# Relation sums of a fused graph-and-expert kernel, written to run on split operands from the fifth group on; weights stored in another shape; every engine's order laid out anew

## The chip, the cores and the metric

The kernel runs on one core of one Trainium2 chip. The metric is device time in microseconds (us) of one execution; the figure for a kernel is the median of its runs. Engines are named as the profile names them: PE is TensorE's matrix product (PEld its weight load), DVE is VectorE, ACT is ScalarE, POOL is GpSimd, and SPq is SyncE's queue, from which nearly all DMAs are issued.

## The reference, cut to what matters

Two residual blocks over 64 graphs of 128 nodes with 128 features. The first one is a gated graph convolution whose forward and backward relations (numbers 2 to 40) do not occur in this adjacency, so that relation 1 alone is left; the second is a mixture of six small experts of which each token takes two.

```python
h = x @ W.T;  g = h @ Wg.T
vals = (h + b) * sigmoid(g + bg)
out = einsum('bnm,bmd->bnd', (adj_t == 1), vals)      # the relation sum
x = x + relu(out)                                      # x from _layernorm(x) above
rh = relu(layernorm(x) @ router_w1 + router_b1)
weights = softmax(top_2(softmax(rh @ router_w2 + router_b2)))
h1 = relu(f @ w1[e] + b1[e]); h2 = relu(h1 @ w2[e] + b2[e]); o = h2 @ w3[e] + b3[e]
x = x + sum_e weights[e] * o                           # f = layernorm(x)
```

## The kernel before

The 64 graphs are worked in 16 groups G[0] to G[15] of four graphs, 512 tokens each; a "128x512" operation is one over a whole group. Each group passes these steps, and several groups are under way at once:

- Graph part: load X and the adjacency; layer norm (`statistics1`, `aggregate1`, `add_eps1` on DVE, `shifts1` on POOL, `normalise1` on ACT); `transpose_norm1` on PE; `norm1_high` (ACT) and `norm1_low` (DVE) split the result into a high and a low part; `gate_products` makes h and g for four graphs in 12 products of 256 columns; `gate_tanh` (ACT) and `values` (DVE) make `vals`; `find_edges` (POOL) makes `loop_edges`, the matrix adj == 1; `sum_edges` is the relation sum, four float32 products of 128x128, one per graph, into the PSUM bank `ps_a`; `residual1` (DVE) adds it to X.
- Router: a second layer norm, `transpose_norm2`, `norm2_high` and `norm2_low`, `router_layer`, `router_relu`, `router_low` (POOL), `logits`, and then 23 small DVE steps (`route`) that end in `turn_weights`. SyncE stores the turned weights to DRAM (`store_weights`, buffer `w_mem`) and reads them back spread over all partitions (`spread_weights`, one 512 KB read for each pair of experts, into `wb`); `w_rows` holds three split parts of them for the bias of the third layer.
- Experts: `first_layer`, `second_layer`, `third_layer` for six experts. Each is a `product` of three float32r matmuls of 512 columns (high by high, high by low, low by high), lines 2062, 2063 and 2065 of the profile. Between them ACT and DVE make the high and low parts (`first_relu`, `first_low`; `weigh`, which multiplies with `wb`, and `weighted_high`), and POOL makes the low part after the weighing (`weighted_low`, 1.29 us each). `transpose_output` and `residual2` end the group.

No scheduler runs: each engine's order is a written list of calls, with a loop `iteration(i)` over the middle groups, and semaphores hold the engines together. PE's two side banks `ps_a` and `ps_b` (together `ps_side`, also seen as `ps_hg`) are shared by transposes, gate products, relation sums and router; `bank_free` names the reader whose end frees a bank. At the start PE runs `idle_products`, products of zeros that nobody reads.

The helper that gives the routing its small PSUM slices is defined inside the kernel function, at line 217:

```python
        def narrow(k):
            return ps_route[:, 8 * LANES + k * GB:8 * LANES + (k + 1) * GB]
```

Of the kernel before, what the change touches and what calls it, by code (L numbers as in the profile page):

```python
# [5 lines left out]
F32 = mybir.dt.float32  # L6
# [19 lines left out]
BIAS_ROWS = 3 * EXPERTS  # L26
BLK = 32
LN_EPS = 1e-5
DMA = 16
# [21 lines left out]
def live(g):  # L51

    return not isinstance(g, int) or 0 <= g < GROUPS

# [36 lines left out]
def adj_ffn_kernel(nc, x, adj, w_fwd, w_bwd, w_loop, wg_fwd, wg_bwd, wg_loop, b_fwd, b_bwd, b_loop,  # L91
                   bg_fwd, bg_bwd, bg_loop, router_w1, router_b1, router_w2, router_b2,
                   expert_w1, expert_b1, expert_w2, expert_b2, expert_w3, expert_b3, out):
    with ExitStack() as ctx:
# [48 lines left out]
        loop_edges = sb("loop_edges", [P, 2, TOK])  # L143
# [14 lines left out]
        vals = sb("vals", [P, GB, P])  # L158
        xf_hi = sb("xf_hi", [P, 2, TOK], F32R)
# [21 lines left out]
        w_mem = nc.dram_tensor("w_mem", (2, 4, LANES, P), F32, kind="Internal").ap()  # L181
# [35 lines left out]
        def narrow(k):  # L217
# [18 lines left out]
        s_priority = sem("s_priority")  # L236
        s_b3_high = sem("s_b3_high")
        s_idle_in = sem("s_idle_in")
        s_router_zero = sem("s_router_zero")
# [37 lines left out]
        s_vals = sem("s_vals")  # L277
        s_edges = sem("s_edges")
# [15 lines left out]
        s_w_stored = sem("s_w_stored")  # L294
        s_wb = [sem(f"s_wb{n}") for n in range(PAIRS)]
# [26 lines left out]
        s_gen_mean = sem("s_gen_mean")  # L322
        s_gen_var = sem("s_gen_var")
# [14 lines left out]
        ROUTE_STEPS = ("z", "sum_z", "max", "shifted", "rank1", "best1", "first", "rest", "e2", "hit2", "sum",  # L338
                       "rank2", "best2", "rsum", "gap", "second", "diff", "both", "tilt", "w", "hi", "whole", "lo")
# [47 lines left out]
        def load_biases(sp):  # L387
            sp.dma_start(bias2[:, :], expert_b2.rearrange("e h -> h e")).then_inc(s_bias_loaded, DMA)
            sp.wait_ge(s_zeroed, 2)
            for n in range(3):  # L390
                sp.dma_start(raw_b3[n * EXPERTS:(n + 1) * EXPERTS], expert_b3).then_inc(s_bias_loaded, DMA)
# [8 lines left out]
        def sp_pipeline(sp, run):  # L400
# [23 lines left out]
            def store_weights(g):  # L424

                if live(g.k):
# [2306 lines left out]
```

## Time and profile before

| what | value |
|---|---|
| median of 3 runs | 322.21 us (320.91 to 323.6) |
| the profiled execution's own time | 320.83 us |
| its span, first to last instruction | 319.0 us |
| PE busy | 302.3 us (95%), 1578 matmuls |
| DVE / ACT / POOL busy | 271.5 / 229.5 / 219.8 us |
| granted TensorE clock, mean | 0.994 of full speed |

Busy time is the time in which at least one instruction of the engine ran. Matmuls overlap in the pipeline, so the distance from one start to the next says more than the length of one. A wait is put down to the instruction whose semaphore came last. The time lies 1.83 us above the span in the profiled execution.

### The profile page before, as it was taken

Reading aid. Unit: us, or ns where it says so; the run is one execution under the profiler, and the core shown is the slowest. Engines: PE = TensorE matmul, PEld = TensorE weight load, DVE = VectorE, ACT = ScalarE, POOL = GpSimd, SP = SyncE. Lnnn points to the kernel's source line nnn. Section 1 sums busy time; section 2 is a strip of 40 time slices with the busy share of each in tenths; the row PEclk is TensorE's granted clock in tenths of the full one; section 3 lists DMA queues with packets and bytes.
Section 4 is the critical chain, followed back from the end, with each engine's and each line's share of the span. In section 5 each row is a group of like instructions: output and inputs, shape, how many; then the busy total and the mean of one; then the engine's idle time right before and its main releaser. Section 6 shows DMA issues by size and latency. Waiting matters only on the chain.

```text
span 319.0 us, 6449 instructions
## 1 busy us (share of the span) xinstructions
PE 302.3 (95%) x1578; PEld 244.3 (77%) x1580; DVE 271.5 (85%) x983; ACT 229.5 (72%) x484; POOL 219.8 (69%) x261
## 2 busy tenths in 40 slices
PE   7989788999999999999999999999999999989993
PEld 3667557878688888888888888888888888776781
DVE  4677899997899999989899999999999798787763
ACT  1757876877787878696878878777877875664551
POOL 6644887686687777777688867797578677464660
PEclk9999999999999999999999999999999999999997
DMA  7910372415343352617253364427060611507512
GB/s 211 219 43 4 105 202 69 158 55 206 101 160 129 107 189 76 233 41 257 53 202 102 83 217 120 166 75 269 6 236 7 204 34 65 179 17 229 205 35 75
DMA packets 43706, 41.02 MB, mean 129 GB/s; under 512 B 10073, under 2 KB 37229, under 8 KB 43662
## 3 DMA queue, kind: packets, MB, share of 16 engines
q1 hardware_dynamic: 43076, 40.33, 39.9%
q8 instruction: 15, 0.25, 0.3%
q10 hardware_dynamic: 586, 0.20, 0.3%
q14 instruction: 29, 0.24, 0.2%
HBM read 35.54 MB, written 4.98 MB: 127 GB/s over the span
## 4 chain that ended last, share of the span: by engine, by line
PE 62%; DMA 7%; issue 5%; DVE 4%; SPq 2%; ACT 1%; POOL 1%; DVEq 0%; ACTq 0%
PE ps_l L2062 16%; PE ps_l L2065 15%; PE ps_l L2063 15%; DMA wb<-w_mem 5%; PE ps_side L2069 5%; PE ps_side L2116 3%; DMA w_mem<-w_turned 2%; PE ps_side L2106 1%; PE ps_side L2105 1%; PE ps_side L2104 1%; PE ps_route L2146 1%; SPq L436 1%; PE ps_l L2181 1%; PE ps_side L2062 1%; PE ps_side L2063 1%
## 5 line engine op out<-in xcount | busy, mean ns | idle before, releaser
L706 POOL TENSOR_TENSOR r_lo<-v,r_hi 128x512 fp32r<-128x512 f32 x94 | 121.0, 1293 | 36.4 <-ACT r_hi L956 36.2
L2062 PE MATMUL ps_l<-r_hi,w_hi 128*128 128x512 f32 x192 | 80.8, 421 | 2.3 <-DVE v L1486 2.2
L1486 DVE SCALAR_TENSOR_TENSOR v<-ps_l,minus_bias,wb 128x512 f32<-128x512 f32 x96 | 70.8, 739 | 10.1 <-issue 4.7
L2065 PE MATMUL ps_l<-r_lo,w_hi 128*128 128x512 f32 x192 | 75.6, 394 | 0.0
L2063 PE MATMUL ps_l<-r_hi,w_lo 128*128 128x512 f32 x192 | 75.5, 393 | 0.0
L948 ACT ACTIVATE r_hi<-ps_l 128x512 fp32r<-128x512 f32 x96 | 56.9, 596 | 25.6 <-PE ps_l L2065 24.4
L956 ACT ACTIVATE r_hi<-v 128x512 fp32r<-128x512 f32 x96 | 60.1, 627 | 17.3 <-DVE v L1486 14.5
L1476 DVE SCALAR_TENSOR_TENSOR r_lo<-ps_l,r_hi 128x512 fp32r<-128x512 f32 x96 | 65.1, 680 | 5.1 <-ACT r_hi L948 3.9
L874 ACT ACTIVATE xn<-X,shift,rstd 128x128 f32<-128x128 f32 x120 | 49.2, 481 | 0.6 <-POOL shift L673 0.3
L2062 PEld LDWEIGHTS ps_l<-r_hi,w_hi 128*128 128x128 f32 x192 | 36.2, 189 | 10.3 <-issue 4.8
L2065 PEld LDWEIGHTS ps_l<-r_lo,w_hi 128*128 128x128 f32 x192 | 36.0, 188 | 8.4
L2063 PEld LDWEIGHTS ps_l<-r_hi,w_lo 128*128 128x128 f32 x192 | 36.3, 189 | 5.4
L2062 PE MATMUL ps_l<-xf_hi,w_hi 128*128 128x512 f32 x96 | 39.2, 408 | 0.9 <-DVE r_lo L1476 0.9
L2065 PE MATMUL ps_l<-xf_lo,w_hi 128*128 128x512 f32 x96 | 37.8, 394 | 0.0
L2063 PE MATMUL ps_l<-xf_hi,w_lo 128*128 128x512 f32 x96 | 37.7, 393 | 0.0
L670 POOL TENSOR_TENSOR rstd<-var_eps,minus_half 128x4 f32<-128x4 f32 x32 | 33.2, 1038 | 0.7 <-DVE var_eps L1415 0.7
L699 POOL TENSOR_TENSOR router_h<-router_all,router_h 128x512 fp32r<-128x512 f32 x16 | 20.8, 1298 | 17.2 <-ACT router_all L929 17.2
L1377 DVE BATCH_NORM_STATS2 stats<-X 128x6 f32<-128x128 f32 x128 | 30.0, 280 | 2.9 <-DMA X<-in_x_dram 2.1
L667 POOL TENSOR_SCALAR minus_mean<-mean_var 128x4 f32<-128x4 f32 x32 | 7.3, 230 | 27.7 <-issue 19.3
L690 POOL TENSOR_SCALAR loop_edges<-adj_in 128x512 f32<-128x512 int32 x16 | 24.1, 1510 | 1.0 <-DVE xn L1430 1.0
L2062 PEld LDWEIGHTS ps_l<-xf_hi,w_hi 128*128 128x128 f32 x96 | 18.0, 188 | 5.5 <-issue 2.2
L2065 PEld LDWEIGHTS ps_l<-xf_lo,w_hi 128*128 128x128 f32 x96 | 18.0, 188 | 4.3
(137 smaller groups left out, 534.5 us busy)
## 6 DMA issues: line engine op xcount, KB each, us to landing
wb<-w_mem SPq DMA_DIRECT2D x48, 512.0 KB, 5.0
X<-in_x_dram SPq DMA_DIRECT2D x16, 256.0 KB, 3.3
adj_in<-in_adj_dram SPq DMA_DIRECT2D x16, 256.0 KB, 2.9
out_dram<-X SPq DMA_DIRECT2D x15, 256.0 KB, 2.5
raw_all<-in_L_ffn_expert_w_dram SPq DMA_DIRECT2D x3, 384.0 KB, 6.2
w_mem<-w_turned SPq DMA_DIRECT2D x64, 12.0 KB
w_rows<-w_mem SPq DMA_DIRECT2D x16, 36.0 KB
out_dram<-out_last SPq DMA_DIRECT2D x1, 256.0 KB, 2.9
```

Of the source, the lines that this page charges most:

```text
L670: nc.gpsimd.tensor_tensor(rstd[:, norm], var_eps[:, norm], minus_half[:, :], ALU.pow)\
L690: nc.gpsimd.tensor_scalar(loop_edges[:, g.buf], adj_in[:, g.buf], 1.0, None, ALU.is_equal)\
L706: nc.gpsimd.tensor_tensor(r2_lo[:, r], v2[:, e % 2], r2_hi[:, r].bitcast(F32), ALU.subtract)\
L874: done = nc.scalar.activation(xn[:, norm, b * P:(b + 1) * P], X_of(g, b), ACT.Identity, bias=shift[:, norm, b:b + 1], scale=rstd[:, norm, ...
L948: nc.scalar.activation(r1_hi[:, e], ps_l1[e % 2][:, :], ACT.Relu).then_inc(s_r1_hi[e], 1)
L956: nc.scalar.activation(r2_hi[:, e % R2_RING], v2[:, e % 2], ACT.Copy).then_inc(s_r2_hi[e], 1)
L1377: done = v.bn_stats(stats[:, norm, b], X_of(g, b))
L1476: v.scalar_tensor_tensor(r1_lo[:, e], ps_l1[e % 2][:, :], 0.0, r1_hi[:, e].bitcast(F32), ALU.max, ALU.subtract).then_inc(s_r1_lo[e], 1)
L1486: v.scalar_tensor_tensor(v2[:, e % 2], ps_l2[e % 2][:, :], minus_bias2[:, e:e + 1], wb[:, buf, e], ALU.max, ALU.mult).then_inc(s_v2[e], 1)
L2062: t.matmul(ps_, w_hi_, x_hi, start=start, stop=False)
L2063: t.matmul(ps_, w_lo_, x_hi, start=False, stop=False)
L2065: return t.matmul(ps_, w_hi_, x_lo, start=False, stop=stop)
```

## The change

A module-level function `narrow(g)` with `NARROW = 4` is added (`g < NARROW`), and `sum_edges`, `values`, `residual1` and three new steps ask `narrow(g.k)`. Where it is false, the relation sum takes a high and a low part of `vals` side by side (`vals_parts`, 256 columns), as one float32r product per graph into `ps_hg`; `values_high` (ACT) and `values_low` (POOL) make the parts and `sum_halves` (DVE) adds the two halves of the result. The function `narrow(k)` that gives PSUM slices stays where it was, inside the kernel function (line 226 now), and these steps are defined inside it too; an access pattern that it returns counts as true.

```diff
+def narrow(g):
+
+    return g < NARROW
...
+            def values_low(g):
+                if gnn and live(g.k) and not narrow(g.k):
...
+            def values_high(g):
+                if gnn and live(g.k) and not narrow(g.k):
...
+            def sum_halves(g):
+                if gnn and live(g.k) and not narrow(g.k):
+                    dve.wait_ge(s_agg, g.c + 1)
+                    v.tensor_tensor(ps_hg[:, :, 0:P], ps_hg[:, :, 0:P], ps_hg[:, :, P:2 * P], ALU.add)\
...
-                        last = t.matmul(ps_a[:, o], loop_edges[:, g.buf, o], vals[:, b], start=True, stop=True)
+                        if narrow(g.k):
+                            last = t.matmul(ps_a[:, o], loop_edges[:, g.buf, o].bitcast(F32), vals[:, b],
+                                            start=True, stop=True)
+                        else:
+                            last = t.matmul(ps_hg[:, b], loop_edges[:, g.buf, o],
+                                            vals_parts[:, b].rearrange("p n d -> p (n d)"), start=True, stop=True)
```

The weights are stored by part instead of by quarter of the tokens: the first of the four stores holds the whole weights, the other three their split parts, and only the read of `w_rows` (now `spread_parts`, 24 rows instead of 18) waits for these.

```diff
-                    for q in range(P // BLK):
-                        sp.dma_start(w_mem[buf, :, :, q * BLK:(q + 1) * BLK].rearrange("k l t -> l k t"),
-                                     w_turned[q * BLK:q * BLK + LANES, :, :]).then_inc(s_w_stored, DMA)
+                    for k in range(4):
+                        sp.dma_start(w_mem[buf, k].rearrange("l (q t) -> q l t", t=BLK), w_turned[:, k, :])\
+                            .then_inc(s_parts_stored if k else s_w_stored, DMA)
...
-                    stored = count(sp, 4 * DMA * (c + 1))
+                    stored = count(sp, DMA * (c + 1))
...
-                    if pair == 0:
-                        wait(sp, s_l3[0], read)
-                        wait(sp, s_w_rows, spread)
-                        sp.dma_start(w_rows[0:BIAS_ROWS, buf, :],
```

All five orders are written anew, from the first call to the last, and so is the order of the 23 routing steps (`sum` now stands ahead of `hit2`, `rsum` and `gap` ahead of where they stood, so that fewer steps follow straight on the one they need). PE has 36 zero products instead of 26, ten of them new and placed behind the first transposes, sums and layers.

SyncE, one group in the middle. Before, the four stores, then the read of the rows, then the three pairs:

```order
L421 DMA adj_in<-in_adj_dram 128x4x128
L436 DMA w_mem<-w_turned 24x4x32 x4
L450 DMA w_rows<-w_mem 18x512
L458 DMA wb<-w_mem 128x1024 x3
L406 DMA out_dram<-X 128x4x128
```

With the change:

```order
L430 DMA adj_in<-in_adj_dram 128x4x128
L446 DMA w_mem<-w_turned 4x32x32 x4
L461 DMA wb<-w_mem 128x1024
L473 DMA w_rows<-w_mem 24x512
L461 DMA wb<-w_mem 128x1024 x2
L415 DMA out_dram<-X 128x4x128
```

The read for the first pair of experts moved ahead of the rows and follows straight on the stores.

PE in the head, from the first group's first layers to the sum or the gate products of the third (`ps_l1` first layer, `ps_l2` second, `ps_l3` third). Before:

```order
L2065 MATMUL ps_l1_1<-xf_lo,w_hi0 128x512
L2062 MATMUL ps_l2_0<-r1_hi,w_hi1 128x512
L2063 MATMUL ps_l2_0<-r1_hi,w_lo1 128x512
L2065 MATMUL ps_l2_0<-r1_lo,w_hi1 128x512
L2062 MATMUL ps_l1_0<-xf_hi,w_hi0 128x512
L2063 MATMUL ps_l1_0<-xf_hi,w_lo0 128x512
L2065 MATMUL ps_l1_0<-xf_lo,w_hi0 128x512
L2146 MATMUL ps_route<-logit_w,router_h 128x12 x4
L2069 MATMUL ps_side<-ident,xn 128x128 x4
```

With the change:

```order
L2209 MATMUL ps_l1_1<-xf_lo,w_hi0 128x512
L2206 MATMUL ps_l1_0<-xf_hi,w_hi0 128x512
L2207 MATMUL ps_l1_0<-xf_hi,w_lo0 128x512
L2209 MATMUL ps_l1_0<-xf_lo,w_hi0 128x512
L2151 MATMUL ps_l2_1<-idle_in 128x512 x3
L2299 MATMUL ps_route<-logit_w,router_h 128x12 x4
L2249 MATMUL ps_side<-hg_hi,xg_hi 128x256
```

The second layer and the transpose of G[1] moved behind; the logits of G[0] are followed at once by the gate products of G[2].

PE in the middle, around the relation sum of one group (G[8] before, G[9] with the change). Before:

```order
L2146 MATMUL ps_route<-logit_w,router_h 128x12 x4
L2062 MATMUL ps_l<-r_hi,w_hi 128x512
L2063 MATMUL ps_l<-r_hi,w_lo 128x512
L2065 MATMUL ps_l<-r_lo,w_hi 128x512
L2116 MATMUL ps_side<-vals,loop_edges 128x128 x4
L2062 MATMUL ps_l<-r_hi,w_hi 128x512
L2063 MATMUL ps_l<-r_hi,w_lo 128x512
L2065 MATMUL ps_l<-r_lo,w_hi 128x512
L2069 MATMUL ps_side<-ident,ffn_t 128x128 x4
```

With the change:

```order
L2265 MATMUL ps_side<-vals,loop_edges 128x128 x4
L2206 MATMUL ps_l_0<-xf_hi,w_hi 128x512
L2207 MATMUL ps_l_0<-xf_hi,w_lo 128x512
L2209 MATMUL ps_l_0<-xf_lo,w_hi 128x512
L2299 MATMUL ps_route<-logit_w,router_h 128x12 x4
L2206 MATMUL ps_l<-r_hi,w_hi 128x512
L2207 MATMUL ps_l<-r_hi,w_lo 128x512
L2209 MATMUL ps_l<-r_lo,w_hi 128x512
L2213 MATMUL ps_side<-ident,xn 128x128 x4
```

The sum stands ahead of the logits instead of behind them, and the first transpose of the next group follows it at a distance of two products and the logits. Its form is the one it had, 128x128, four per group; in the whole listing of the changed kernel all 16 sums are line 2265, and no row writes or reads `vals_parts`.

## Rows read from the trace of the kernel before

**Rows 1.** Stretches of the core: us, busy us (instructions) of each engine, clock, DMA.
```profile
0.00:90.00 90.00, 80.66 (x417) 59.96 (x420) 72.60 (x291) 61.94 (x134) 59.84 (x98) 1.00 0.42 122
90.00:275.00 185.00, 185.00 (x999) 156.58 (x998) 169.42 (x617) 145.81 (x310) 138.66 (x148) 1.00 0.41 134
275.00:319.00 44.00, 36.61 (x166) 27.74 (x164) 29.47 (x77) 21.79 (x42) 21.31 (x17) 0.96 0.37 118
```

**Rows 2.** TensorE's waits in 0 to 90 us: who waits, for whom, us, times, longest.
```profile
PE ps_side L2116 <- DVE vals L1451: 2.0, 3, 1.1
PE ps_l L2062 <- DVE v L1486: 1.6, 2, 1.1
PE ps_side L2104 <- ACT router_all L929: 1.4, 1, 1.4
```

**Rows 3.** The same from 275 us to the end.
```profile
PE ps_l L2062 <- DVE r_lo L1476: 0.6, 1, 0.6
PE ps_side L2062 <- DVE xf_lo L1444: 0.6, 1, 0.6
PE ps_l L2062 <- DVE v L1486: 0.6, 1, 0.6
```

**Rows 4.** One group period of 17.48 us, as in rows 1.
```profile
110.81:128.29 17.48, 17.48 (x96) 14.79 (x96) 16.16 (x61) 14.07 (x30) 13.22 (x15) 1.00 0.42 144
```

**Rows 5.** TensorE in order of time near 160 us: start us, us, line, operation.
```profile
159.87 0.28 PE L2104 MATMUL ps_side<-hg_hi,xg_hi 128*128 128x256 f32 x1
...
161.27 0.39 PE L2062 MATMUL ps_l<-xf_hi,w_hi 128*128 128x512 f32 x1
...
163.09 1.05 PE L2116 MATMUL ps_side<-vals,loop_edges 128*128 128x128 f32 x8
163.90 0.48 PE L2062 MATMUL ps_l<-r_hi,w_hi 128*128 128x512 f32 x1
164.22 0.39 PE L2063 MATMUL ps_l<-r_hi,w_lo 128*128 128x512 f32 x1
```

**Rows 6.** TensorE in the head, in order of time.
```profile
14.17 1.13 PE L2116 MATMUL ps_side<-vals,loop_edges 128*128 128x128 f32 x8 [0.62 <-DVE vals L1451]
...
19.87 0.61 PE L2007 MATMUL ps_l<-idle_in 128*128 128x512 bf16 x2
...
24.33 0.63 PE L2069 MATMUL ps_side<-ident,xn 128*128 128x128 f32 x4
...
31.18 0.58 PE L2146 MATMUL ps_route<-logit_w,router_h 128*128 128x12 f32 x4 [0.73 <-POOL router_h L699]
...
36.31 0.38 PE L2104 MATMUL ps_side<-hg_hi,xg_hi 128*128 128x256 f32 x1 [1.40 <-ACT router_all L929]
...
45.12 0.47 PE L2062 MATMUL ps_l<-r_hi,w_hi 128*128 128x512 f32 x1 [1.09 <-DVE v L1486]
```

**Rows 7.** Costliest groups of DVE, ACT and POOL: count, busy us, mean ns, idle before.
```profile
L706 POOL TENSOR_TENSOR r_lo<-v,r_hi 128x512 fp32r<-128x512 f32 x94 | 121.0, 1293 | 36.4 <-ACT r_hi L956 36.2
...
L948 ACT ACTIVATE r_hi<-ps_l 128x512 fp32r<-128x512 f32 x96 | 56.9, 596 | 25.6 <-PE ps_l L2065 24.4
...
L1476 DVE SCALAR_TENSOR_TENSOR r_lo<-ps_l,r_hi 128x512 fp32r<-128x512 f32 x96 | 65.1, 680 | 5.1 <-ACT r_hi L948 3.9
```

**Rows 8.** DVE's waits in 0 to 90 us.
```profile
DVE vals L1451 <- ACT gate L896: 2.7, 3, 1.5
```

**Rows 9.** SyncE's queue after the weights of one group are turned.
```profile
157.61 1.58 SPq L436 DMA_DIRECT2D w_mem<-w_turned  x4
160.27 0.28 SPq L450 DMA_DIRECT2D w_rows<-w_mem  x1
160.75 1.84 SPq L458 DMA_DIRECT2D wb<-w_mem  x3
```

**Rows 10.** The weighing product on DVE in the tail, where it waits for weights.
```profile
294.32 0.75 DVE L1486 SCALAR_TENSOR_TENSOR v<-ps_l,minus_bias,wb 128x512 f32<-128x512 f32 x1 [0.60 <-DMA wb<-w_mem]
...
300.95 0.75 DVE L1486 SCALAR_TENSOR_TENSOR v<-ps_l,minus_bias,wb 128x512 f32<-128x512 f32 x1 [1.10 <-DMA wb<-w_mem]
```

More of the change, by code:

```diff
@@ new lines, in dve_pipeline @@
+                aggregate1(G[4])
+                route(G[0], "rank1", "best1")
+                values(G[2])
+                route(G[0], "first")
+                collect_over(G[4])
+                route(G[0], "rest")
+                first_low(G[0], 3)
+                route(G[0], "e2", "sum")
+                add_eps1(G[4])
+                route(G[0], "hit2", "rsum", "rank2", "gap", "best2")
+                residual1(G[2])
+                route(G[0], "second")
+                statistics2(G[2], 1)
@@ L1595, in dve_pipeline @@
+                route(G[0], "diff")
                 norm2_low(G[1])
-                route(G[0], "first", "rest", "e2", "hit2", "sum", "rank2", "best2", "rsum", "gap", "second", "diff",
-                      "both", "tilt", "w", "hi", "whole", "lo")
+                route(G[0], "tilt", "both", "w", "hi", "whole", "lo")
                 turn_weights(G[0])
-                first_low(G[0], 2)
-                statistics1(G[4], 1)
-                values(G[2])
-                route(G[1], "z")
-                first_low(G[0], 3)
@@ L1619, in dve_pipeline @@
-                route(G[1], "best1")
-                statistics1(G[4], 0)
-                route(G[1], "first", "rest")
+                route(G[1], "second")
+                residual1(G[3])
+                route(G[1], "diff", "tilt", "both")
                 first_low(G[1], 1)
+                route(G[1], "w")
+                norm2_low(G[2])
                 weigh(G[0], 2)
-                aggregate1(G[4])
-                collect_over(G[3])
-                route(G[1], "e2")
-                norm2_low(G[2])
@@ new lines, in dve_pipeline @@
+                weigh(G[2], 5)
+                route(G[4], "rank1")
+                first_low(G[3], 4)
+                route(G[4], "best1")
+                residual2(G[1])
+                route(G[4], "first")
+                first_low(G[3], 5)
+                route(G[4], "rest")
+                weigh(G[3], 0)
+                route(G[4], "e2", "sum")
+                weigh(G[3], 1)
+                route(G[4], "hit2", "rsum")
+                norm1_low(G[6])
+                route(G[4], "rank2", "gap")
@@ new lines, in dve_pipeline @@
+                norm2_low(G[5])
+                route(G[4], "best2")
+                first_low(G[4], 0)
+                route(G[4], "second")
+                for i in range(4, 9):
+                    iteration(i, i, i % 2)
+                first_low(G[9], 1)
+                route(G[9], "diff")
+                weigh(G[8], 2)
+                route(G[9], "tilt", "both")
+                statistics1(G[13], 0)
+                route(G[9], "w")
+                values(G[11])
+                route(G[9], "hi", "whole", "lo")
@@ L2342, in pe_pipeline @@
                 third_layer(G[2], 2)
[L2343 to L2345 removed]
+                transpose_norm1(G[6])
+                first_layer(G[3], 5)
+                transpose_output(G[1], ("residual1", G[5]))
                 second_layer(G[3], 0)
[L2347 to L2349 removed]
+                for i in range(4, 10):
@@ new lines, in pe_pipeline @@
+                third_layer(G[9], 0)
+                first_layer(G[10], 3)
+                router_layer(G[11], ("values", G[12]))
+                second_layer(G[9], 4)
+                third_layer(G[9], 1)
+                second_layer(G[9], 5)
+                sum_edges(G[12], ("router", G[11]))
+                first_layer(G[10], 4)
+                logits(G[11])
+                third_layer(G[9], 2)
+                first_layer(G[10], 5)
+                transpose_output(G[8], ("residual1", G[12]))
```

1491 lines of the change are left out of this document (801 added, 690 removed).

## The prediction

> **What bounds the kernel now.** Read first the busy time by stretches. From 90 to 275 us PE is busy 185.00 of 185.00 us; all its idle time lies at the two ends, 9.3 us in the first 90 and 7.4 us in the last 44 [rows 1]. So the end of the run is set by PE's work plus its gaps at the ends. Next, one group period in the middle: 17.48 us, all of it PE, beside 16.16 us of DVE, 14.07 of ACT and 13.22 of POOL [rows 4]. DVE has 1.3 us to spare per group; it is second in line, and an order that makes it late can stop PE. Third, PE's waits. In the head it waits for `vals` (2.0 us), for the router's ReLU (1.4) and for `v`, the weighed activations (1.6) [rows 2]; in the tail three waits of 0.6 us each stand in the rows [rows 3], and 4.9 us of the idle time there come after the last matmul (the last transposes end near 314.1 of 319.0). The timeline of the head shows where: before the sum of G[0], before the logits of G[0] at 31.18, before the gate products of G[2] at 36.31 (1.40 us), and at 45.12, where the first product that needs weighed data waits 1.09 us [rows 6].
>
> **The relation sums: nothing.** The change is written to take them from four float32 products to four float32r ones of 256 columns. It would pay on PE: the four old ones take 0.81 us (163.09 to 163.90), and the product behind them starts its follower after 0.32 instead of 0.23 us, so 0.90 in all; twelve products of the new width take 1.40 us (159.87 to 161.27), so four take 0.47 [rows 5]. But the code does not reach that path. The steps call `narrow(g.k)` inside the kernel function, where the old helper of that name is defined; it returns a slice of PSUM, which counts as true for every group. The listing bears this out: 16 sums of the old form, no row of the parts. So PE's work per group stays 17.48 us, no engine gets a new operation, and the middle of the run stays as long as it is, provided that the new order keeps PE fed.
>
> **The new order in the middle: nothing, with thin places.** I placed the new loop's calls on PE's clock with the steps of the rows: a product of three is 0.70 us, DVE's 128x512 steps 0.60 to 0.68, ACT's 0.60, POOL's 1.29 [rows 5, 7]. The thinnest place is behind the relation sum. `transpose_norm1` of the next group writes the same bank as the sum and waits for `residual1`. Before, about 5 us of other products lay between the two; now it is one first-layer product, the logits and one third-layer product, 0.70 + 0.44 + 0.70 = 1.84 us. DVE needs about 0.2 us for the signal and 0.68 for `residual1`, so PE does not wait if DVE comes to it within 0.9 us of the sum's end. Ahead of it stand two steps whose inputs are ready 1.8 and 3.2 us earlier, and DVE has 1.3 us of air per group [rows 4]. I take nothing here; the price if it fails is a rival below. The routing steps in their new order cost DVE nothing more and save a bubble or two, in an engine that is not the bound.
>
> **The weights' way: earlier, but seldom waited for.** In the middle the four stores are issued in 1.58 us, the read of the rows follows 2.66 us after the first of them and the first pair 3.14 us after it (157.61, 160.27, 160.75) [rows 9]. With the change the first pair waits for the first store alone, which by the same rows can have landed about when the fourth is issued: the first store begins 1.2 us ahead of the fourth, and the fourth took 160.27 - 159.19 = 1.1 us from its issue's end to be seen. So the first pair's read starts near 1.6 us after the first store instead of 3.14, 1.5 us sooner; the other pairs stay where they are. The fixed-cost rule of the Trainium skill (DMA: Bandwidth & Descriptors, Anatomy of one DMA) says that most of a small DMA's 2 us is the wait until the last byte is confirmed in the target memory, HBM the slowest; by it splitting the stores does not slow the first one. The same page's Specifications hold that transfers under 512 B run below line rate; the stores grow from 4 x 96 to 4 x 128 lines of 128 B, so by it the last of them would land up to a third later, 1.1 becoming 1.5 us, which touches only `w_rows`. PE never waits for these in the middle. In the tail it does, through DVE, twice: 0.60 us at 294.32 and 1.10 at 300.95 [rows 10]. The first of these is the second pair of G[14], which used to be read last and is now read ahead of the third; the second is the first pair of G[15]. I count 0.5 us for this part in the tail, between 0 and 1.2.
>
> **The head: the largest term.** Ten more zero products: two take 0.61 us from first start to last end, one alone about 0.39, so 0.22 each [rows 6], 2.2 us of PE time if none falls into a wait. Against them stands the new order. I walked both orders through the head with the durations above. The first transpose of G[0], its gate products and its sum come later than before, since centring products and zero products stand ahead of them (gate products at about 12.7 instead of 10.9, sum at 15.8 instead of 14.17). The transpose of the second norm of G[0] no longer waits for the sum of G[1]: about 23.8 instead of 24.33. Then it turns. The logits of G[0] come at 29.4 instead of 31.18, because POOL's `router_low` (1.29 us) is covered by a layer of work that needs no second-layer weights; the gate products of G[2] follow at 29.9 instead of 36.31, since the wait for the second router is gone from their front [rows 6]. DVE turns the weights of G[0] at 37.1, as before, and PE starts the product of 45.12 at about the same time, 45.1, but by then has done 3.45 us more: the gate products (1.40) and the sum (0.90) of G[3], one transpose (0.44) and one first layer (0.70). Walking on to 60 us the lead is 4.5 us, the ten zero products already in it. DVE can follow: it is idle for 17.4 of the first 90 us [rows 1], 2.7 of them in front of `values` [rows 8]. A walk leaves out what it does not see, and the lead cannot exceed PE's idle 9.3 less what starting up costs. From below, the order may gain nothing and the zero products be paid in full: +2.2. From above: all waits of rows 2 and what else can go, less the zero products, -6. I take -4.0, near the walk, which rests on more rows than either end.
>
> **The tail.** The same walk from the last sum on: with the new order the sum of G[15] comes some 3 us further from the end, and the chain to its last weights (norm, router, 23 routing steps, store and read) ends at about 32.4 us behind that sum where PE asks for them at 34.6. Of the three waits of 0.6 us [rows 3] I take one as gone, with the 0.5 of the weights' way: -1.0 together, between -2.5 and +1.
>
> **Sum.** 319.0 - 4.0 - 1.0 = 314.0 us of span, 314.0 + 1.83 = 315.8 us for such an execution. The profiled execution (320.83) lies 1.4 us under the median of 322.21, so the forecast in the median's terms is 317.2 us.
>
> **Rivals.**
> - *DVE eats the lead.* From 40 to 90 us DVE is busy nine tenths of the time, and PE can lead only as far as DVE's idle time lets it. If DVE comes to each step one bubble later than in my walk, 2 or 3 us of the lead are lost and the tail gives nothing: 317.2 + 3 + 1 = 321.2 us. For it: DVE's 72.6 us of work in the first 90 [rows 1]. Against it: much of its idle time lies before 30 us, where the new order moves work forward.
> - *Slower: the bank behind the relation sum.* If DVE reaches `residual1` more than 0.9 us after the sum's end, PE stands still in front of `transpose_norm1` with all layers queued behind it, in every group of the loop. It decides from a lateness of 0.9 us; at 1.5 us each of 11 groups costs 0.6, 6.6 us, and the head's gain shrinks with it to 1: 322.2 + 6.6 - 1 = 327.8 us. For it: 1.84 us is the shortest such distance in the order. Against it: DVE's air of 1.3 us per group.
> - *The lead is larger.* All of the head's waits go and both weights waits of the tail: -6 - 2.5: 313.7 us.
> - *The sums do run in one pass.* Then 12 groups save 0.43 us each (0.90 - 0.47), 5.2 us more: 312.0 us. The listing speaks against it.
>
> **How the numbers follow.** Chances: forecast 0.55 (315 to 319, its gain between 3.2 and 7), DVE eats the lead 0.27 (319 to 322.5), larger lead 0.07, slower 0.09 (324 to 330), one pass 0.02. A measurement of this kernel tells about 1% from no change, 3.2 us: faster than 319.0 has 0.55 x 0.97 + 0.07 + 0.02 = 0.62, slower than 325.4 has 0.09, the rest 0.29. The range takes the forecast, the first rival and most of the larger lead, 313.5 to 323.5, and leaves out the slow case and the far end of the fast ones, about 0.15.
>
> **What would show it.** In the profile after: 128 records of the relation sum in float32, no `vals_parts`; a period of 17.48 us in the middle with PE busy throughout; the product that is at 45.12 now at about the same time, with the sum of G[3] ahead of it; the loop's first sums 4 us earlier than their partners; the first `wb` read 1.5 us nearer to the stores. I am wrong if PE has waits between 90 and 275 us, above all in front of a transpose for X, or if the zero products of the head stand where PE would have worked.

## The result, and the profile of the changed kernel

The changed kernel takes 316.75 us (median of 4 runs, 316.17 to 317.78), the kernel before 321.56 beside it; the ratio is 0.9871, 95% interval 0.9833 to 0.9908. Run again with experiments it came to 316.62 us, ratio 0.9873 (0.9842 to 0.9904). The forecast was 317.2. The profiled execution took 316.7 us, its span is 315.0, 4.0 us less than the span before.

The stretches of the changed kernel, in the columns of [rows 1] (the middle ends at 271 us here, so that the last stretch is again 44 us):

```profile
0.00:90.00 90.00, 84.35 (x439) 62.40 (x443) 74.34 (x301) 64.26 (x140) 62.79 (x102) 1.00 0.46 129
90.00:271.00 181.00, 180.77 (x971) 152.31 (x970) 165.37 (x600) 140.92 (x302) 135.11 (x143) 1.00 0.44 135
271.00:315.00 44.00, 39.16 (x181) 31.13 (x179) 31.53 (x84) 23.43 (x45) 22.90 (x18) 0.97 0.39 123
```

PE's idle time fell from 9.3 to 5.7 us in the first 90, from 7.4 to 4.8 in the last 44, and is 0.2 in between: 6.0 us in all. Its busy time rose by 2.0 (302.3 to 304.3), about what ten zero products cost. 6.0 - 2.0 is the 4.0 us of the span. Part of the last stretch is no work of PE: from the issue of the last output store to the end of the span it is 4.1 us before and 3.4 after.

```profile
314.93 0.38 SPq L595 DMA_DIRECT2D out_dram<-out_last  x1
```

```profile
311.60 0.38 SPq L628 DMA_DIRECT2D out_dram<-out_last  x1
```

The first line is of the kernel before (span 319.0), the second of the changed one (315.0). The store itself is the same, and it takes 3.0 to 3.6 us in the profiles of all later runs but one, 3.0 in the one with the old orders (the storing alone); so these 0.7 us of the 4.0 are more likely the two executions' scatter than the change's.

PE's waits up to 90 us, against [rows 2]:

```profile
PE ps_l L2206 <- DVE v L1595: 1.9, 3, 1.1
...
PE ps_side L2265 <- DVE vals L1550: 0.8, 1, 0.8
```

The wait for the router's ReLU (1.4) is gone, the one for `vals` fell from 2.0 to 0.8, and the one for `v` is 1.9 instead of 1.6. In the tail, of [rows 3] nothing is left; one wait for the last output stands there, which the kernel before has too.

The head in order of time, against [rows 6] (gate products and sum of G[0], transpose of its second norm, its logits, gate products of G[2], sum of G[3], first product on weighed data):

```profile
12.57 0.39 PE L2249 MATMUL ps_side<-hg_hi,xg_hi 128*128 128x256 f32 x1
...
15.74 1.13 PE L2265 MATMUL ps_side<-vals,loop_edges 128*128 128x128 f32 x8
...
23.81 0.60 PE L2213 MATMUL ps_side<-ident,xn 128*128 128x128 f32 x4 [0.16 <-issue]
...
29.93 0.58 PE L2299 MATMUL ps_route<-logit_w,router_h 128*128 128x12 f32 x4
30.37 0.36 PE L2249 MATMUL ps_side<-hg_hi,xg_hi 128*128 128x256 f32 x1
...
44.52 1.13 PE L2265 MATMUL ps_side<-vals,loop_edges 128*128 128x128 f32 x8 [0.80 <-DVE vals L1550]
...
47.19 0.47 PE L2206 MATMUL ps_l<-r_hi,w_hi 128*128 128x512 f32 x1 [0.39 <-DVE v L1595]
```

One period in the middle, against [rows 4]:

```profile
124.97:142.54 17.57, 17.57 (x95) 14.82 (x94) 16.43 (x61) 13.96 (x31) 13.29 (x15) 1.00 0.46 142
```

PE has no wait in it, yet it is 0.09 us longer than before. SyncE's queue, against [rows 9]:

```profile
140.20 2.18 SPq L446 DMA_DIRECT2D w_mem<-w_turned  x4
142.56 0.35 SPq L461 DMA_DIRECT2D wb<-w_mem  x1
143.84 0.33 SPq L473 DMA_DIRECT2D w_rows<-w_mem  x1
144.34 0.82 SPq L461 DMA_DIRECT2D wb<-w_mem  x2
```

The four stores now take 2.18 us to issue, not 1.58; the first pair's read begins 2.36 us after the first store, not 3.14.

**Where the 4 us are**, by the starts of two sums that both kernels have:

| stretch, us | before | after | after, again | PE's work, after less before | gain for the same work |
|---|---|---|---|---|---|
| start to the sum of G[5] | 93.16 | 89.84 | 89.26 | -1.8 | 1.5 and 2.1 |
| sum of G[5] to sum of G[15] | 175.50 | 175.47 | 175.47 | -1.1 | -1.1 and -1.1 |
| sum of G[15] to the end | 50.35 | 49.67 | 49.47 | +3.0 | 3.6 and 3.8 |

The sums alone mislead, since the new order moved them against the rest of the work. Between the two sums stand 577 products of 512 columns and 200 records of 128 instead of 580 and 204; behind the last sum stand 171 products of 512 columns instead of 162, and one more transpose and one more block of logits, four records each. By the distances of such products, 0.23 us and 0.11 us, this gives the fifth column, an estimate that leaves the zero products out; the last column is the difference of the times plus the fifth. So the head gave 1.5 to 2.1 us, its ten zero products paid, the middle cost 1.1, and the tail gave 3.6 to 3.8, of which 1.9 are PE's waits there (2.6 before, 0.7 after) and 0.7 to 0.9 the last store. The rest, about 1 us, are products that follow each other at more than their usual distance in the old order; it was not broken down further.

### The profile page after: what moved, and what is told of

It reads as the page before. It is cut to its first block and busy times, and to the rows that moved or that the text cites. A ratio compares the mean times of both kernels' runs of the same rounds, so it can differ in the third digit from the quotient of the medians.

```text
span 315.0 us, 6439 instructions
## 1 busy us (share of the span) xinstructions
PE 304.3 (97%) x1587; PEld 245.8 (78%) x1590; DVE 271.2 (86%) x983; ACT 228.6 (73%) x484; POOL 220.8 (70%) x261
## 5 line engine op out<-in xcount | busy, mean ns | idle before, releaser
L2206 PE MATMUL ps_l<-r_hi,w_hi 128*128 128x512 f32 x192 | 79.6, 415 | 1.9 <-DVE v L1595 1.9
L989 ACT ACTIVATE r_hi<-ps_l 128x512 fp32r<-128x512 f32 x96 | 55.6, 595 | 16.7 <-PE ps_l L2209 16.0
L2206 PE MATMUL ps_l<-xf_hi,w_hi 128*128 128x512 f32 x96 | 40.5, 422 | 0.0
L1473 DVE BATCH_NORM_STATS2 stats<-X 128x6 f32<-128x128 f32 x128 | 29.3, 280 | 2.8 <-DMA X<-in_x_dram 2.0
L724 POOL TENSOR_SCALAR loop_edges<-adj_in 128x512 fp32r<-128x512 int32 x16 | 24.2, 1513 | 4.8 <-PE ps_side L2265 3.8
L2207 PEld LDWEIGHTS ps_l<-xf_hi,w_lo 128*128 128x128 f32 x96 | 18.1, 189 | 2.3
```

The source lines that it names most:

```text
L724: nc.gpsimd.tensor_scalar(loop_edges[:, g.buf], adj_in[:, g.buf], 1.0, None, ALU.is_equal)\
L989: nc.scalar.activation(r1_hi[:, e], ps_l1[e % 2][:, :], ACT.Relu).then_inc(s_r1_hi[e], 1)
L1473: done = v.bn_stats(stats[:, norm, b], X_of(g, b))
L2206: t.matmul(ps_, w_hi_, x_hi, start=start, stop=False)
L2207: t.matmul(ps_, w_lo_, x_hi, start=False, stop=False)
```

## The experiments

All times are medians beside runs of the kernel before on the same chip. Executions differ in TensorE's granted clock (below). So besides the median I give the median of the executions whose mean clock is 0.995 or more ("at clock"); for the kernel before, beside the first four kernels, it is 320.04 us (12 of 22 executions), for the changed kernel 316.35 (5 of 6). This number leaves out what a kernel may itself do to the clock, so it cannot replace the median.

**The changed kernel again.**

> The changed kernel once more, beside the other three on one chip, so that they can be compared with it directly. Theory A: 316.5 to 317, ratio to before 0.987, period in the middle 17.57 us as in its first profile (the 0.09 us over the kernel before belong to the kernel). Theory B: the 0.09 us were this execution's or that chip's own, and the period here is 17.48.

316.62 us. The period is 17.57 us in this profile too, so the 0.09 us belong to the kernel.

**The orders alone.** The new orders over the old stores and reads:

```diff
-EXPERT_ROWS = BLK // GB
+EXPERT_ROWS = EXPERTS
...
-                    for k in range(4):
-                        sp.dma_start(w_mem[buf, k].rearrange("l (q t) -> q l t", t=BLK), w_turned[:, k, :])\
+                    for q in range(P // BLK):
+                        sp.dma_start(w_mem[buf, :, :, q * BLK:(q + 1) * BLK].rearrange("k l t -> l k t"),
+                                     w_turned[q * BLK:q * BLK + LANES, :, :]).then_inc(s_w_stored, DMA)
...
-                spread_weights(G[0], 0)
                 spread_parts(G[0])
+                spread_weights(G[0], 0)
```

> The new orders with the old way of storing: four stores by quarter of the tokens, w_rows (18 rows) read first, then the three pairs. Theory A (orders carry it, as I predicted): the head's 4 us stay, the 0.5 us of the weights' way in the tail come back, so about 317.2 us, ratio to before 0.986 to 0.990; PE's idle time in the head as in the changed kernel (5.7 us), a wait of 0.3 to 1.1 us for wb again in the tail. Theory B (the storing carries it): the time goes back most of the way, over 320 us. Theory C (the 0.09 us that each group of the changed kernel takes longer, 17.57 against 17.48, come from the larger stores): the period falls back to 17.48 and the time is about 316 us, 0.5 to 1 us below the changed kernel.

319.41 us, ratio 0.9944 (0.9911 to 0.9977); 316.7 at clock, but only two of twelve executions had it. By the median all three theories miss: 1.4 us of the 4.2 are left, and the ratio lies clear of the 0.986 to 0.990 of theory A. Its period is 17.45 us, 0.12 under the changed kernel's: that part of theory C holds. Against it, the head is later: from the sum of G[0] to that of G[5] it takes 75.88 us, the changed kernel 74.09 and 73.34. PE stands for `v` longer:

```profile
PE ps_l L2205 <- DVE v L1594: 4.0, 3, 2.3
```

No wait for `wb` came back in the tail (49.13 us from the last sum to the end). The router's wait and the three waits of [rows 3] are gone here too, so it is the orders that removed them. What the storing gives in the profiles lies in the head (1.8 to 2.5 us), and it costs in the middle (1.2). That the orders carry most of the gain is shown at equal clock only, on two executions. Ten of twelve executions had a low clock, against one of six of the changed kernel and one of eleven of the next kernel on the same chip, and ten of 22 of the kernel before. Whether the storing has a part in this, for instance through PE's stop of 2.3 us that it shortens, is neither shown nor excluded.

**The storing alone**, in the kernel before (the edit of the change; the rows read behind each group's first pair).

> The kernel before, its orders untouched, with the new storing alone: whole weights first, three stores of the split parts behind, w_rows read after the first pair. Theory A: only the tail's waits for wb (0.6 and 1.1 us of DVE, 0.6 of PE) can fall, so 0 to -0.6 us, ratio 0.998 to 1.000. Theory B (the storing carries the gain): -3 us or more, ratio 0.99. Theory C (the larger stores cost PE 0.09 us per group): the period is 17.57 instead of 17.48 and the kernel is about 1 us slower, ratio 1.001 to 1.003.

319.67 us, ratio 0.9948 (0.9925 to 0.9971); 319.5 at clock against 320.04, so 0.5 us, with a period of 17.51 against 17.48. At clock that is theory A's size; the median's 1.2 us are twice as much, and the interval leaves out its 0.998 (ten of 22 executions of the kernel before had a low clock, one of eleven here). The two ratios multiplied, 0.9892, lie within the interval of the whole change.

**Eight zero products out** (one ahead of the second norm's transpose of G[0], seven from 29 to 35 us).

> The changed kernel without its eight zero products between 29 and 35 us (28 are left of 36). Theory A (they stand where PE waits anyway, as I predicted): the idle time shows up in their place, and the time is that of the changed kernel within 0.3 us, as long as the granted clock stays at full. Theory B (they delay PE's work): eight by 0.22 us, up to 1.8 us less, ratio to before about 0.981. Theory C (they hold the clock): PE idle for 1 us or more in a row there, the granted clock falls to the lower level for a stretch behind it, and the time rises by 1 us or more.

316.87 us against 316.62; at clock 315.6 (three executions) against 316.35, so up to 0.7 us is not excluded by the times. From the sum of G[0] to that of G[2] the kernel takes 17.70 us; the kernel with sums of 128 columns below, which has the eight and the same fall of the clock ahead of this stretch, takes 17.70 as well. They fill waits, as theory A says: a wait of 0.73 us for `router_h` stands in their place. The clock fell in this profile too, but at 13 us, ahead of the place where they are missing.

**The sums really in one pass of 256 columns.** The old helper renamed, so that `narrow(g.k)` finds the new function. ScalarE copies one half out of PSUM first. By the Trainium skill (PSUM — Partial Sum Buffer, Specifications (TRN2)) an instruction of VectorE takes at most one tensor input from PSUM; no run here shows it. The path as the change writes it, without this copy, was not run.

```diff
-        def narrow(k):
+        def slim(k):
...
+            def copy_half(g):
+                if gnn and live(g.k) and not narrow(g.k):
+                    act.wait_ge(s_agg, g.c + 1)
+                    nc.scalar.activation(half[:, :, :], ps_hg[:, :, P:2 * P], ACT.Copy).then_inc(s_half, 1)
...
-                    v.tensor_tensor(ps_hg[:, :, 0:P], ps_hg[:, :, 0:P], ps_hg[:, :, P:2 * P], ALU.add)\
+                    v.tensor_tensor(ps_hg[:, :, 0:P], ps_hg[:, :, 0:P], half[:, :, :], ALU.add)\
```

> The changed kernel with the old PSUM helper renamed, so that the module's narrow(g) decides and twelve groups do sum in one pass (256 columns, high and low part side by side). One step more than the diff: ScalarE copies the low half of the result to SBUF ahead of the addition of the halves. Theory A (TensorE's work alone sets the period): 0.90 becomes about 0.47 us per group, the period falls from 17.57 to 17.1 us, 12 x 0.43 = 5.2 us less than the changed kernel, 311.5 us. Theory B (the chain behind the sum decides): the copy (0.6), the addition (0.7) and the residual (0.7) now stand between the sum and the first transpose of the next group, which has 1.84 us of products ahead of it; TensorE waits about 0.5 to 1.5 us in each of 11 groups in front of a transpose, VectorE has 16.8 us of work in a period of 17.1, and the time is that of the changed kernel or up to 6 us more, 316 to 323 us.

337.82 us, ratio 1.0524 (1.0481 to 1.0567): 21 us more than the changed kernel, beyond theory B's range. PE in one period (the sum, then the transpose that follows it), and PE's waits over the run:

```profile
131.21 0.64 PE L2284 MATMUL ps_side<-vals_parts,loop_edges 128*128 128x256 f32 x4
131.68 0.40 PE L2222 MATMUL ps_l<-xf_hi,w_hi 128*128 128x512 f32 x1
...
135.46 0.63 PE L2229 MATMUL ps_side<-ident,xn 128*128 128x128 f32 x4 [1.78 <-DVE X L1590]
```

```profile
PE ps_side L2229 <- DVE X L1590: 17.7, 11, 1.8
```

The sum is as cheap as I had costed it: 0.47 us, and the product behind it keeps its 0.24. The chain behind it is what costs, 1.6 us in each of 11 groups. ScalarE's and VectorE's steps in it:

```profile
133.26 0.60 ACT L946 ACTIVATE half<-ps_side 128x512 f32<-128x512 f32 x1
```

```profile
133.89 0.70 DVE L1580 TENSOR_TENSOR ps_side<-ps_side,half 128x512 f32<-128x512 f32 x1 [2.53 <-ACT half L946]
...
134.63 0.69 DVE L1590 SCALAR_TENSOR_TENSOR X<-ps_side,X 128x512 f32<-128x512 f32 x1
```

About 1.4 us of the 1.78 is my place for the copy: the sum ends at 131.85, ScalarE reached the copy at 133.26. Even without that, copy, addition and residual (2.0 us) are more than the 1.84 us of products ahead of the transpose. What would be left, about 0.4 us of waiting against 0.43 saved, is an estimate from these rows; no run has the copy at a better place, so this one does not price the path at its best. And standing PE lost clock: the mean from 90 to 200 us is 0.95, with four stretches of 3 to 4 us at the lower level between 95 and 219 us.

**Two products of 128 columns instead**, added up in the old bank; no chain is lengthened.

```diff
-                            last = t.matmul(ps_hg[:, b], loop_edges[:, g.buf, o],
-                                            vals_parts[:, b].rearrange("p n d -> p (n d)"), start=True, stop=True)
+                            t.matmul(ps_a[:, o], loop_edges[:, g.buf, o], vals_parts[:, b, 0], start=True, stop=False)
+                            last = t.matmul(ps_a[:, o], loop_edges[:, g.buf, o], vals_parts[:, b, 1],
+                                            start=False, stop=True)
```

> As the one before, but each graph's sum is two float32r products of 128 columns, the high and the low part of vals added up in the old bank; no addition of halves, no second bank, so only ScalarE (0.6 us) and GpSimd (1.3 us) have more to do. Theory A (a float32r product's time goes with its columns, 0.116 us at 256 and 0.231 at 512): 0.058 us each, eight of them 0.46 instead of 0.81, and the time falls by 12 x 0.35 = 4.2 us under the changed kernel, 312.5 us. Theory B (there is a floor near 0.116 us): eight take 0.93, and the time rises by 1 to 1.5 us. Theory C (at 128 columns float32r is no faster than float32, 0.20 us each): eight take 1.6 us, 12 x 0.8 = 9.6 us more, 326 us.

317.17 us, ratio 0.9866; the period is 17.57, unchanged. PE, the end of one sum and what follows:

```profile
127.29 0.27 PE L2259 MATMUL ps_side<-vals_parts,loop_edges 128*128 128x128 f32 x1
127.40 0.27 PE L2260 MATMUL ps_side<-vals_parts,loop_edges 128*128 128x128 f32 x1
127.51 0.45 PE L2198 MATMUL ps_l<-xf_hi,w_hi 128*128 128x512 f32 x1
```

A float32r product of 128 columns follows the last by 0.11 us, like one of 256 (0.12): theory B's floor. Eight take 0.84 us and the product behind them 0.29, together what the old sum took (0.81 and 0.32), so theory B's rise of 1 us did not come. GpSimd's 12 further steps of 1.3 us cost nothing.

**First pair ahead of the rows, old stores.** As the orders alone, with the read of `w_rows` behind the first pair.

> The new orders with the old four stores (by quarter, 24 lanes, 18 rows), but the first pair's read ahead of that of w_rows; between e1_orders and the changed kernel. Theory A (what the storing gives is the earlier read of pairs in the head, on which the third layers of G[0] and G[1] wait): the wait of 2.3 us in front of the product near 62 us is about 2.0, the first pair's read comes 0.5 us sooner than in e1_orders, and the time is 0.5 us under it at the same clock. Theory B (the larger stores cost TensorE 0.12 us in each group): the period is 17.45 as in e1_orders, against 17.57 in the changed kernel, whatever the order of the reads. Theory C (the order of the reads makes the period): 17.57 here too.

316.57 us, ratio 0.9826 (0.9777 to 0.9874); at clock 314.9 (three executions), under the changed kernel. The period is 17.45: theory B, the order of the reads does not make it. Against the orders alone (316.7, two executions) the earlier pair seems worth more than the 0.5 us I gave it, on few executions. In the profiled execution PE stood 2.84 us for `v` in front of the product at 64.11, where theory A had 2.0 and the orders alone 2.3; why it is longer stays open. Then:

```profile
61.00:64.00 3.00, 0.28 (x2) 0.00 (x0) 0.79 (x3) 0.00 (x0) 1.29 (x1) 0.87 0.83 284
64.00:70.00 6.00, 5.89 (x20) 5.24 (x21) 4.26 (x15) 2.92 (x6) 2.53 (x2) 0.50 0.15 44
```

(columns as in [rows 1]; the clock is the third number from the end). Behind the stop the clock is at its lower level for 6 us, so the stop cost twice.

**Pair 0 of G[1] first.** The wait for `v` near 62 us is for the first pair of G[1], and the changed kernel reads that group's pair 4 and 5 ahead of it:

```diff
-                spread_weights(G[1], 2)
+                spread_weights(G[1], 0)
                 spread_parts(G[1])
-                spread_weights(G[1], 0)
+                spread_weights(G[1], 2)
```

> The changed kernel with one thing changed: for G[1] the pair of experts 0 and 1 is read first and the pair 4 and 5 third, where the changed kernel reads 4 and 5 first. Theory A (VectorE stands for 1.83 us at 61.75, and TensorE 1.07 us at 62.65, because that pair was issued at 57.0 behind 4 and 5): both waits go, 0.8 to 1.1 us less than the changed kernel, 315.6 us. Theory B (TensorE stands later instead, for the pair 2 and 3 or 4 and 5, or VectorE makes the next step late): no gain.

316.22 us, ratio 0.9842 (0.9801 to 0.9883); its profiled execution took 313.88 us with a span of 312.1, 2.1 us under the changed kernel's second profile (314.2). From the sum of G[3] to that of G[4] it takes 22.8 us instead of 24.7 to 25.0. Theory A: both waits near 62 us went. Its size, 0.8 to 1.1 us, is about that of the ratios (0.9842 against 0.9873, 1 us); the 2.1 us are of the profiled executions, and four of six had a low clock.

**Both together.**

> The version the runs point to: e6_pair_first (new orders, old quarter stores of 24 lanes, first pair ahead of the rows) and e7_pair0 (pair 0 and 1 of G[1] first) together. Theory A (the two are independent: 0.12 us less in each of about 11 groups, and the waits for v near 62 us gone): 1.4 us under e7_pair0, at full clock 312.5 us, ratio to before 0.977 to 0.980; no wait for v over 0.5 us in the head; since e6_pair_first lost its clock behind a stop of 2.8 us there, no fall of the clock near 63 us. Theory B (the later landing of the first pair, which waits for all four stores, costs the head what the period gives): 314 us.

313.99 us, ratio 0.9772 (0.974 to 0.9804), faster than both kernels: 2.3% under the one before; against the changed kernel 0.9772/0.9873 = 0.990, each by its own runs of the kernel before, on different chips. The profiled execution has a span of 310.8, no wait for `v` in the head and no fall of the clock before the end. The ratio and the waits are theory A's. Its 312.5 us at full clock are not reached (313.9 at clock, on a chip where the kernel before takes 321.3), so the time alone would fit theory B's 314 as well. The period:

```profile
121.81:139.26 17.45, 17.45 (x96) 14.81 (x95) 16.48 (x61) 13.97 (x32) 13.30 (x15) 1.00 0.51 142
```

**32 lanes, in the old form of four quarters.**

```diff
-                                     w_turned[q * BLK:q * BLK + LANES, :, :]).then_inc(s_w_stored, DMA)
+                                     w_turned[q * BLK:(q + 1) * BLK, :, :]).then_inc(s_w_stored, DMA)
```

> e8_combo with 32 lanes stored by quarter instead of 24, and 24 rows read for w_rows instead of 18: as many lines as in the changed kernel (4 x 128 of 128 B), in the old form. Theory A (the amount costs TensorE the 0.12 us per group): the period is 17.57 and the time 1.4 us over e8_combo. Theory B (the form by part does it, each store over all 128 partitions instead of 32 or 24): the period stays 17.45, the time within 0.3 us of e8_combo.

315.99 us, 2.0 over the version before it (1.8 at clock), of which 1.2 lie between the sums of G[5] and G[15] in the profiles:

```profile
108.66:126.23 17.57, 17.57 (x95) 14.81 (x94) 16.42 (x61) 13.95 (x31) 13.28 (x15) 1.00 0.50 142
```

The form by part is not the cause; the step from 24 lanes and 18 rows to 32 and 24 is. In the head it also makes PE wait 1.8 us for `v`.

**Three zero products among the centring products.**

```diff
-                idle_products(pe, 3)
                 transpose_norm1(G[0])
                 pe_centre_first(pe, 0)
+                idle_products(pe, 1)
                 pe_centre_first(pe, 1)
```

> e8_combo with its three zero products ahead of the first transpose put one by one between the centring products (128 columns wide, half of them with a single row on the contracted side) that fill 9 to 13 us. Theory A (the granted clock falls to the lower level from 13.2 to about 16.7 us in some executions because of what TensorE ran just before, as in e1_orders, e3_zero28 and e5_two128): it falls in none, the spread of the runs shrinks, and the median comes 0.5 to 1 us under e8_combo's. Theory B (those falls come whatever runs before): as many runs with a low clock as e8_combo, same median within 0.5 us.

314.2 against 313.99 us, and two of six executions had a mean clock under 0.99. The profiled one fell to the lower level from 11 to 18 us, longer than in the others that fell there. Theory B; what makes the clock fall there stays open.

**The stores twice.**

> e8_combo with the four stores of each group but the last issued a second time, behind the reads, to a DRAM tensor that nobody reads: the suspected cost doubled. Theory A (each line that these stores move takes about 1 ns from TensorE, 0.12 us for 128 lines): 384 more lines, 0.37 us more per group, the period 17.8 us, 5 us more in all. Theory B (the period is not set by the number of lines stored): 17.45 to 17.5, within 1 us of e8_combo.

```profile
106.25:123.69 17.44, 17.44 (x96) 14.81 (x95) 16.48 (x61) 13.96 (x32) 13.29 (x15) 1.00 0.49 144
```

The period is 17.44: moving twice the lines costs PE nothing in the middle, theory B. The time, 316.15 us, is 2.2 over the combined version all the same, more than I allowed. In the two profiles, whose spans differ by 3.4 us, the clock's fall at 13 us makes the first sum 1.8 us later, and the last output store takes 5.05 us from its issue to the end of the span instead of 3.48. Whether the second stores cause the latter is not shown.

## Why the prediction was right, and where it missed

The time was right, the sum behind it only in part: the head gave half of its term or less, the tail more than three times its term, and the middle cost 1.1 us where nothing had been put. That these errors cancel is luck.

- **The relation sums: right.** 16 sums of the old form, no `vals_parts`. The rival in which the sums do run gave 312.0 us; built, that path took 337.8, since I had priced PE's products (correctly) and not the steps that stand behind them. By the rows most of the waiting is the place of my copy, so the rival's price is refuted only for the path as I built it.
- **The head: the milestone right, the gain mis-sized.** -4.0 predicted, -1.5 and -2.1 measured for the same work. The sum of G[5] does come 3.3 to 3.9 us earlier, which is the sign that I had named, but 1.8 us of that are products that the new order puts behind the sum, and they have to be done in the tail. My lead of 4.5 us at 60 us is 2.8 and 3.0 us by the products that are left then, and 1.5 and 2.1 at 90 us. The walk was within 0.15 us up to 24 us, 0.5 late at the logits of G[0] (29.4 against 29.93), 0.9 at the turn (37.1 against 37.98), and 2.1 at the first product on weighed data (45.1 against 47.19). The 37.1 was misread: that is where the stores of the kernel before start, its turn is at 36.70; like with like the turn came 1.3 us later, not "as before". From the turn to the first `v` 8.3 us pass instead of 7.5. That zero products cost nothing where PE waits anyway is shown by the trace for the eight that were taken out.
- **The tail: -1.0 predicted, -3.6 and -3.8 measured for the same work.** All three waits of [rows 3] went (1.9 us), not one; 0.7 to 0.9 are the last output store, which no step of mine contained.
- **The middle: the order right, the period missed.** PE waits for no transpose, and the thin place of 1.84 us held. One wait of 0.2 us, for `values` to free a side bank, stands at 210 us, where I had said that there would be none. But I said that the period stays at 17.48, and it is 17.57. The new order itself gives 17.45 (the orders alone); the 32 lanes and 24 rows add 0.12. From the sum of G[5] to that of G[15] the orders alone take 174.3 us and the changed kernel 175.47. The kernel before takes 175.50, but with 1.1 us more work in between: the middle lost about 1.1 us that I had put at nothing.
- **The weights' way: the size missed, and the place.** The step that failed: "the first pair's read starts near 1.6 us after the first store". It is 2.36. The read stands behind the issue of the other three stores on SyncE, which grew from 1.58 to 2.18 us (140.20 to 142.38; the read follows at 142.56). The landing alone would not have given 1.6 either: the trace has the first store's semaphore complete at 142.12, 1.92 us after its issue began. The 0.5 us were put down to the tail. There the orders alone have no waits for weights either. In the head, where I counted nothing for it, the storing shortens PE's two longer waits for `v` from 0.81 + 2.31 to 0.39 + 1.07 (one of 1.5 in the second profile).
- **The last store: the number right, the reason not.** The read of the rows begins 1.46 us after the stores' issue ends, where I had 1.5 instead of 1.1. I had worked the third out from 4 x 128 instead of 4 x 96 lines of 128 B. The Trainium skill (DMA: Bandwidth & Descriptors, Specifications) puts the smallest transfer for the full rate at 512 B; that rule is not tested here, since the lines have 128 B in every kernel. But the run with 32 lanes in quarters stores just as many lines, and there the read that waits for all four stores follows 1.16 us after their issue (1.09 with 24 lanes). So the number of lines does not make the third; the form by part does. Its stores move at up to 56 GB/s in the profile, those by quarter at up to 112, and the trace has 4 closing packets of 4 bytes for each of them instead of 16, which suggests that fewer DMA engines share one store.
- **The other rivals.** "DVE eats the lead" did not happen in the middle; in the head DVE does hold PE up (1.9 us for `v`), but because of weights that come late. The slower case did not happen in the changed kernel; it is what the built one-pass path shows, at 1.6 us a group.

The sum of 314.0 us for the span came to 315.0 and 314.2.

## What to carry to other kernels

When a step of a bounded engine is made cheaper, price what its result must pass before its bank is free again: here 0.43 us saved on PE stood against 1.6 us of waiting, most of it for one badly placed copy. In a queue of DMAs, a read that depends on the first of several stores still waits for the issue of all that stand ahead of it, and in the start-up of a pipeline the first reads belong in the order in which they are used. Compare periods and milestones as well as medians; they tell 0.1 us per group where the median's spread is 2 us. But when the order has changed, count the work on each side of a milestone before you compare: here the same sum stood 1.8 us of work earlier, and half of the head's apparent gain was that.

## What the runs showed of the hardware that I had not expected

**PE's pace depends on something other than its own work.** Between the sums of G[5] and G[15] the mean distance of two successive 512-column products is 231.5 ns in the kernel before. With the new orders it is 230.8 to 230.9 in the kernels of 24 lanes (orders alone, combined, stores twice) and 233.0 in those of 32 (changed kernel, 32 lanes in quarters); the storing alone, in the old orders, makes 232.1 of the 231.5; for 256 columns it is 116.7 in the changed and the combined kernel. 58 products of the wide kind in a period by 2.1 ns are the 0.12 us. Shown: the step to 32 lanes and 24 rows does it; the form of the stores, the order of the reads and doubled traffic do not. Not tried is what of that step: it also enlarges `bias2_lanes` from 6x18 to 6x24 floats, 144 bytes per partition, ahead of all tiles that PE reads in the middle, so where these lie may be it, or the content of the rows. That is open.

**The clock falls in some executions and not in others.** The profiles of seven of the twelve kernels run show the lower level (0.50, 1.2 GHz) for 3 to 7 us, beginning at 11 to 14 us. The orders alone, us by us, in the columns of [rows 1]:

```profile
12.00:13.00 1.00, 1.00 (x6) 0.72 (x6) 0.56 (x4) 0.45 (x2) 1.00 (x2) 1.00 0.65 192
13.00:14.00 1.00, 1.00 (x5) 0.88 (x6) 0.16 (x1) 0.56 (x1) 1.00 (x4) 0.67 1.15 346
14.00:15.00 1.00, 1.00 (x7) 1.00 (x6) 0.00 (x0) 0.00 (x0) 0.36 (x3) 0.50 1.20 293
15.00:16.00 1.00, 1.00 (x7) 1.00 (x7) 0.00 (x0) 0.00 (x0) 0.00 (x0) 0.50 1.16 284
16.00:17.00 1.00, 1.00 (x5) 0.70 (x4) 0.15 (x1) 0.78 (x2) 0.00 (x0) 0.62 1.12 276
```

PE was busy in every microsecond from 8 us on before it. The sum of G[0] then starts at 17.92 us instead of 15.74 or 15.92, some 2 us that the rest of the run does not make good, as much as half of what the change gains.

The start of the execution tells more than the edits, which except for that of the centring products leave PE's list up to 13 us as it is. The zero products at the very start follow each other at 0.43 us and, from some point on, at 0.21: there the clock has risen from the lower level. The same five of them in the changed kernel and in the orders alone:

```profile
5.08 1.24 PE L2151 MATMUL ps_l<-idle_in 128*128 128x512 bf16 x5
```

```profile
5.09 1.95 PE L2150 MATMUL ps_l<-idle_in 128*128 128x512 bf16 x5
```

Among the profiles of the new orders, all six in which the rise came at 6.1 to 7.1 us show the fall at 12.9 to 13.9 us, and the five in which it came at 4.2 to 5.4 us do not; the run with the centring products, the only one with another list there, rose at 4.2 and fell at 11.0, after PE had stood for 0.9 us between 8 and 9. The storing alone, in the old orders, rose at 6.5 and fell at 37.2 instead, behind a wait of 1.4 us that the kernel before has too, without a fall. That the late rise causes the fall is not shown, nor what decides when it comes.
